# Last stage of a four-stage transformer block: rounding moved to ScalarE by a constant added in f32, maxima over groups of rows, x turned in f32

## The diff under test

- VectorE no longer rounds y and ScalarE no longer takes its absolute value. ScalarE adds 12582912 + 0x6600 to the scaled y in f32; the low 16 bits of the sum, read as fp16, are 1536 plus the rounded value. TensorE loads them as weights with a stride of two fp16 elements. The preparation sums w2 over its hidden features (16 matmuls and a copy), and one more matmul for each of the 4 tiles of a sequence subtracts 1536 times that sum.
- The running maximum of 16 chunks becomes 5 reductions over groups of rows of y (4, 4, 4, 2 and 2 chunks, each but the first with the maximum so far as one row more), with the absolute value taken in the reduction.
- x is turned by 16 f32 transposes per sequence in place of 32 fp16 ones; ScalarE writes the high part from PSUM, VectorE the low part. The earlier conversions (4 by ScalarE, 4 by GpSimd) are gone.
- GpSimd adds the left tap of 10 chunks, before 7.
- After the last pass ScalarE rounds, and all 4 tiles are accumulated together in 4 banks instead of 2 and then 2.

```diff
+HALF_ONES = 1536.0
+ROUND16 = ROUND + 0x6600
...
+                act.wait_ge(col_done, 1)
+                act.activation(colsum, psum[:, 0, :], ACT.Copy).then_inc(col_stored, 1)
+
+            def tensor(pe):
+                pe.wait_ge(rounded, 1)
+                for m in range(MH):
+                    last = pe.matmul(psum[:, 0, :], ones16, w2[:, m, :], start=(m == 0), stop=(m == MH - 1))
+                last.then_inc(col_done, 1)
...
+                pool.memset(minus12, -HALF_ONES / P).then_inc(steps16, 1)
...
+            GROUPS = [4, 4, 4, 2, 2]
+            ends = [sum(GROUPS[:i + 1]) for i in range(len(GROUPS))]
+            row = [m + sum(1 for e in ends if e <= m) for m in range(MH)]
+            y = s.cut([MH + len(GROUPS) - 1, SEQ], F32)
+            YC, LB, FB = 5, 2, 4
...
-            YC, LB, FB = 6, 2, 4
...
-            by_pool = [3, 4, 5, 6, 8, 12, 13]
+            by_pool = [2, 3, 4, 5, 6, 7, 9, 10, 12, 13]
...
                 def turn_x(seq, t, ahead):
...
-                    pe.wait_ge(xl_done, START + seq * NT + t + 1)
-                    for half, src in enumerate((xh, xl)):
-                        for k in range(KC):
-                            last = pe.transpose(bank16(6 + t % 2)[:, half * KC + k, :], src[:, t, k * P:(k + 1) * P], id16[:])
+                    pe.wait_ge(xd_done, START + seq * NT + t + 1)
+                    for k in range(KC):
+                        last = pe.transpose(psum[:, 6 + t % 2, k * P:(k + 1) * P], xn[:, t, k * P:(k + 1) * P], id32[:])
...
+                def project(to, m, t):
+
+                    if m == 0:
+                        pe.matmul(to, w["minus12"], w["colsum"], start=True, stop=False)
+                    ins = pe.matmul(to, z16[:, m, t * P:(t + 1) * P, 0], w["w2"][:, m, :], start=False,
+                                    stop=(m == MH - 1))
...
-                for t0 in (0, 2):
-                    for m in range(MH):
-                        second(NSEQ, m, t0)
+                pe.wait_ge(conv3, START + NSEQ * MH)
+                for m in range(MH):
+                    pe.wait_ge(hq_done, START + (NSEQ - 1) * MH + m + 1)
+                    for t in range(NT):
+                        project(psum[:, t, :], m, t)
...
-                def hi(seq, t):
-                    act.wait_ge(xd_done, START + seq * NT + t + 1)
-                    act.activation(xh[:, t, :], xn[:, t, :], ACT.Copy).then_inc(xh_done, 1)
...
-                    act.activation(xT[:, :, t * P:(t + 1) * P], bank16(6 + t % 2), ACT.Copy).then_inc(misc_free, 1)
+                    act.activation(xT[:, 0, :, t * P:(t + 1) * P],
+                                   psum[:, 6 + t % 2, :].rearrange("p (k n) -> p k n", k=KC), ACT.Copy).then_inc(x_hi, 1)
+
+                def round_y(b, m):
+                    act.wait_ge(scaled, START + (b - 1) * MH + m + 1)
+                    if m == 0 and not (isinstance(b, int) and b == 1):
+                        act.wait_ge(out_done, START + (b - 1) * NT)
+                    act.activation(z[:, m, :], y[:, row[m], :], ACT.Identity, bias=w["round16"]).then_inc(hq_done, 1)
...
-                            act.activation(ab[:, m % 2, :], y[:, m, :], ACT.Abs).then_inc(absd, 1)
...
+                def store_x_lo(seq, t):
+                    dve.wait_ge(x_hi, START + seq * NT + t + 1)
+                    dve.tensor_tensor(xT[:, 1, :, t * P:(t + 1) * P],
+                                      psum[:, 6 + t % 2, :].rearrange("p (k n) -> p k n", k=KC),
+                                      xT[:, 0, :, t * P:(t + 1) * P], ALU.subtract).then_inc(misc_free, 1)
...
                 def maximum(b, m):
...
-                        dve.tensor_tensor(amax, amax, ab[:, m % 2, :], ALU.max).then_inc(maxed, 1)
+                    if m + 1 not in ends:
+                        return
...
+                    first, to = row[m - GROUPS[g] + 1] - (1 if g else 0), amax if m == MH - 1 else y[:, row[m] + 1, :]
+                    dve.tensor_reduce(to, y[:, first:row[m] + 1, :].rearrange("p m n -> p n m"), AX_X, ALU.max,
+                                      apply_absolute_value=True).then_inc(maxed, 1)
...
-                def round_y(b, m):
...
-                    dve.tensor_scalar(hq[:, m, :], y[:, m, :], ROUND, ROUND, ALU.add, ALU.subtract).then_inc(hq_done, 1)
...
-                def lo(seq, t):
-                    pool.wait_ge(xh_done, START + seq * NT + t + 1)
-                    pool.tensor_tensor(xl[:, t, :], xn[:, t, :], xh[:, t, :], ALU.subtract).then_inc(xl_done, 1)
```

More of the change, by code:

```diff
@@ L1319, in prepare_ffn1 @@
             dq, roundc = consts[:, 92:94], consts[:, 94:95]
-            got, summed, steps, all_sums, up = (sem(f"prep_ffn1_{n}") for n in
-                                                ("loaded", "summed", "steps", "all_sums", "rounded_up"))
-            early, small = sem("prep_ffn1_early"), sem("prep_ffn1_conv")
+            got, summed, steps, all_sums, up, rounded, col_done, col_stored = (sem(f"prep_ffn1_{n}") for n in (
+                "loaded", "summed", "steps", "all_sums", "rounded_up", "rounded", "column_sums", "column_sums_stored"))
+            early, small, steps16 = sem("prep_ffn1_early"), sem("prep_ffn1_conv"), sem("prep_ffn1_constants")
+            spare = Space(ctxT[:].rearrange("p a c n -> p (a c n)"), 2 * 2 * CC * NSEQ * NKEY)
+            colsum, ones16, minus12 = spare.cut([DM], F16), spare.cut([P], F16), spare.cut([P], F16)
+            round16, holder16 = spare.cut([1], F32), spare.cut([1], F32)
             def source(i):
@@ L1385, in vector @@
                 step(dve.memset(roundc, ROUND))
+                dve.wait_ge(steps16, 3)
                 ahead["x_statistics"](dve)
@@ L1400, in vector @@
                     step(dve.tensor_scalar(result(i), result(i), -1.0, None, ALU.max))
+                dve.memset(holder16, 0.0).then_inc(rounded, 1)
+                dve.wait_ge(col_stored, 1)
             parts["sync"].append(sync)
-            for e, f in zip(ENGINES[1:4], (gpsimd, scalar, vector)):
+            for e, f in zip(ENGINES[1:], (gpsimd, scalar, vector, tensor)):
                 parts[e].append(f)
             ahead["ffn1"] = sync_early
-            return dict(w1=w1, w2=w2, cw=cw, cb=cb, dq=dq, roundc=roundc)
+            return dict(w1=w1, w2=w2, cw=cw, cb=cb, dq=dq, roundc=roundc, colsum=colsum, minus12=minus12,
+                        round16=round16, spare=spare)
         def ffn1(w):
-            s, sw = work(), weights()
+            s, sw, sp = work(), weights(), w["spare"]
+            z16 = s.cut([MH, SEQ, 2], F16)
+            s.at = 0
+            z = s.cut([MH, SEQ], F32)
+            xn = s.cut([NT, DM], F32)
+            GROUPS = [4, 4, 4, 2, 2]
[3 more added lines that the diff above has]
+            YC, LB, FB = 5, 2, 4
+            lb = s.cut([LB, SEQ], F32)
             sw.at = 4 * KC * HID
-            hq = sw.cut([MH, SEQ], F16)
-            xh = sw.cut([NT, DM], F16)
+            xT = sw.cut([2, KC, SEQ], F16)
+            yc = sw.cut([YC, SEQ], F32)
             diag_s = sw.cut([NT, P], F32)
@@ L1419, in ffn1 @@
             ax, sx, aa, rx, hm, hs, ho, hr = (sw.cut([NT], F32) for _ in range(8))
[L1420 to L1423, removed]
-            YC, LB, FB = 6, 2, 4
[L1425 to L1428, removed]
+            amax, s_b = sw.cut([SEQ], F32), sp.cut([SEQ], F32)
+            (normed, ax_done, scales, sx_done, x_up, xd_done, x_hi, fc_done, conv1, left, added, conv2,
+             conv3, silu, maxed, misc_done, misc_free, hscale, diag_s_done, scaled, hq_done,
              out_done, out_free) = (counter(f"ffn1_{n}") for n in (
-                 "normed", "x_max", "x_scale_steps", "x_scale", "x_rounded_up", "x_dequantised", "x_hi", "x_lo",
+                 "normed", "x_max", "x_scale_steps", "x_scale", "x_rounded_up", "x_dequantised", "x_hi",
                  "fc_computed", "conv_mid", "left_scaled", "conv_left_added", "conv_left", "conv_right", "silu",
-                 "abs", "maxed", "misc_computed", "misc_evacuated", "h_scale_steps", "diag_s",
+                 "maxed", "misc_computed", "misc_evacuated", "h_scale_steps", "diag_s",
                  "y_scaled", "hq", "out_computed", "out_evacuated"))
@@ L1527, in second @@
                     for t in (t0, t0 + 1):
[L1528 to L1531, removed]
+                        project(psum[:, FB + t % 2, :], m, t)
                 def body(part, b):
@@ L1539, in body @@
                         for n in range(2 * KC):
-                            last = pe.matmul(psum[:, m % FB, :], w["w1"][:, n % KC, m * P:(m + 1) * P], xT[:, n, :],
+                            last = pe.matmul(psum[:, m % FB, :], w["w1"][:, n % KC, m * P:(m + 1) * P], xT[:, n // KC, n % KC, :],
                                              start=(n == 0), stop=(n == 2 * KC - 1))
@@ L1576, in round_up, with round_last @@
                                        scale=sx[:, t:t + 1]).then_inc(x_up, 1)
-                def hi(seq, t):
```

(57 more changed lines are left out.)

36 lines of the change are left out of this document (11 added, 25 removed).

## What the kernel has to compute

```python
def act_quant(x):
    scale = 127.0 / jnp.clip(jnp.max(jnp.abs(x), axis=-1, keepdims=True), 1e-05)
    return jnp.clip(jnp.round(x * scale), -128, 127) / scale
def weight_quant(w):
    scale = 1.0 / jnp.clip(jnp.mean(jnp.abs(w)), 1e-05)
    return jnp.clip(jnp.round(w * scale), -1, 1) / scale
...
h = bit_linear(x, w1)                # act_quant(x) @ weight_quant(w1).T, 512 -> 2048
h = depthwise_conv1d(h.transpose(0, 2, 1), conv_w, conv_b)   # 3 taps along the sequence
h = jax.nn.silu(h.transpose(0, 2, 1))
return bit_linear(h, w2)             # act_quant(h) @ weight_quant(w2).T, 2048 -> 512
```

## Where the time went without the edit

| what | value |
|---|---|
| time, median of 3 | 2595.93 us |
| span of the profiled execution | 2600.6 us |
| the profiled execution's busy time, whole span | PE 80%, PEld 44%, DVE 59%, ACT 50%, POOL 28% |
| last stage, from the first transpose of x | 2053.7 us to the end |
| copy of the scales to SBUF (L1669), once per pass | x8, first at 2115.1 us, last at 2564.9 us |
| chain from the last of these copies to the end | 35.7 us |

### Profiler output for the unedited kernel

How to read it: one execution, slowest core, us unless ns; L and a number is a source line. 1 busy time by engine, 2 the same in 40 slices (tenths; PEclk the granted TensorE clock), 3 DMA queues, 4 the chain that set the end, 5 groups by cost and what they waited for, 6 DMA issues and landing times. The chain is left out here.

```text
span 2600.6 us, 42678 instructions
## 1 busy us (share of the span) xinstructions
PE 2073.2 (80%) x15880; PEld 1153.1 (44%) x15880; DVE 1531.9 (59%) x2512; ACT 1291.2 (50%) x1746; POOL 719.5 (28%) x651
## 2 busy tenths in 40 slices
PE   2589898999885799999998488888887367777776
PEld 2266556655663344444443255555554123333332
DVE  6355545554546644444444555555554789999997
ACT  2265436543654533333332355666565666666662
POOL 0043324331430011111100022222222155555563
PEclk9999999999996799999999699989898689999997
DMA  7000000000011100000000200000000000000000
GB/s 261 1 2 2 2 2 2 2 2 2 2 66 68 41 1 0 0 0 0 0 0 15 99 2 0 0 0 0 0 0 34 0 1 17 16 16 16 16 16 33
DMA packets 22113, 47.67 MB, mean 18 GB/s; under 512 B 4449, under 2 KB 4450, under 8 KB 20578
## 3 DMA queue, kind: packets, MB, share of 16 engines
q1 hardware_dynamic: 22002, 46.02, 4.8%
HBM read 37.63 MB, written 8.39 MB: 18 GB/s over the span
## 5 line engine op out<-in xcount | busy, mean ns | idle before, releaser
L689 ACT ACTIVATE work_mem<-psum 77x2048 f16<-77x2048 f16 x128 | 238.7, 1865 | 98.3 <-PE psum L586 98.2
L552 PE MATMUL psum<-work_mem,w_mem 128*128 128x512 f16 x1152 | 262.2, 385 | 30.9 <-DVE work_mem L739 16.7
L834 POOL TENSOR_TENSOR work_mem<-work_mem 128x616 f16<-128x616 f32 x128 | 174.1, 1360 | 399.8 <-ACT work_mem L678 399.8
L615 PE MATMUL psum<-w_mem,work_mem 128*128 128x512 f16 x1152 | 274.4, 395 | 1.6 <-DVE work_mem L786 1.5
L1540 PE MATMUL psum<-work_mem,w_mem 128*128 128x512 f16 x1024 | 250.0, 395 | 6.8 <-DVE work_mem L1706 5.7
L1189 PE MATMUL psum<-w_mem,work_mem 128*128 128x512 f16 x1024 | 235.3, 393 | 17.0 <-DVE work_mem L1245 17.0
L1175 PE MATMUL psum<-work_mem,w_mem 128*128 128x512 f16 x1024 | 242.3, 379 | 0.0
L1528 PE MATMUL psum<-w_mem 128*128 128x512 f16 x512 | 139.4, 398 | 111.9 <-DVE w_mem L1676 98.8
L845 POOL TENSOR_TENSOR work_mem<-work_mem 128x512 f16<-128x512 f32 (+1 forms) x128 | 117.8, 920 | 347.6 <-ACT work_mem L696 347.6
L749 DVE SCALAR_TENSOR_TENSOR work_mem<-psum,consts,work_mem 128x512 f16<-128x512 f32 x96 | 67.7, 746 | 240.5 <-ACT work_mem L668 240.5
L1770 POOL TENSOR_TENSOR work_mem<-work_mem 128x512 f32<-128x512 f32 x120 | 165.0, 1401 | 120.2 <-DVE work_mem L1669 120.2
(11 more groups left out here) (239 smaller groups left out, 3955.9 us busy)
## 6 DMA issues: line engine op xcount, KB each, us to landing
x_sb<-in_x SPq DMA_DIRECT2D x8, 1024.0 KB, 14.3
out_x<-x_sb SPq DMA_DIRECT2D x8, 1024.0 KB, 4.3
w_mem<-in_w_fc SPq DMA_DIRECT2D x1, 4096.0 KB, 14.6
work_mem<-in_w_proj SPq DMA_DIRECT2D x1, 4096.0 KB, 13.8
work_mem<-in_w2T SPq DMA_DIRECT2D x4, 1024.0 KB, 10.7
work_mem<-in_L_wkv SPq DMA_DIRECT2D x1, 3072.0 KB, 14.0
w_mem<-in_w1T SPq DMA_DIRECT2D x3, 1024.0 KB, 7.6
work_mem<-in_L_wq SPq DMA_DIRECT2D x1, 2048.0 KB, 7.7
```

Of the source, the lines that this page charges most:

```text
L552: last = pe.matmul(psum[:, bank_of[q_group[p]] + i, :], wq[:, wi, k, j * P:(j + 1) * P], xT[:, xi * KC + k, :], start=(n == 0), stop=(n == ...
L615: last = pe.matmul(psum[:, 7, :], oT[:, oi, c, :], wo[:, wi, c, :], start=(n == 0), stop=(n == 3 * OC - 1))
L689: act.activation(eT[0:NKEY, :, :, :].rearrange("p a h n -> p (a h) n"), bank16(2, 2)[0:NKEY], ACT.Copy).then_inc(plan.evacuated["g1"], 1)
L834: pool.tensor_tensor(el[:, u % 2], e, eh[:, u % 2], ALU.subtract).then_inc(ssplit, 1)
```

## Forecast, written ahead of the run

No engine bounds alone; GpSimd's chain was expected to set the pass. Seven passes -60 us, first pass -5, tail -8, preparation +8, start -4: -69 us in sum, giving 2527 us, between 2490 and 2562.

## Measured

The kernel now needs 1.0% more time.

The changed kernel takes 2625.25 us (median of 4 runs, 2614.2 to 2629.22) against 2595.53 us before (4 runs). The ratio is 1.0101, with an interval of 1.0076 to 1.0126: 1% slower.

What follows compares the result with a forecast made beforehand.

Steps and rivals of the forecast that it cites:

- That VectorE loses work: Steady pass of the last stage: VectorE loses rounding and maxima (28 us), gains reductions (11 to 13 us); about 61 to 47 us.
- That no engine is the bound alone and GpSimd's chain sets the middle of the pass: Steady pass: after the scales, 16 scalings with 8 left taps between them on GpSimd take 34 us.
- That only matmuls and transposes follow, 14.5 us, and then 6 us to the next scales: End of a pass: second matmuls after the last rounding, with transposes, 14.5 us; about 6 us until scales; pass 55 to 56.
- The forecast for seven passes: First to last copy of the scales, 449.8 us before: 8.5 us less a pass, 60 us less over seven.
- The first pass: First pass of the last stage: it loses the absolute values, 5 us less.
- That the strided forms could be slow: Passes: strided weight loads 0.2 us more per matmul, reductions twice the time; pass 66 us, kernel 2610 us; slower had 0.05.
- The tail, the start and the preparation: Both ends of the kernel: tail saves 8 us, preparation adds 8 us, start without two conversions gives 4 us back.

## Review

### Why the prediction was wrong

The forecast was 2527 us, 2.7% faster; the kernel became 1.0% slower (2625.25 against 2595.53 us). In the last stage each pass multiplies one sequence with w1; meanwhile GpSimd scales the hidden layer y of the sequence before, and TensorE multiplies it, rounded, with w2. The main cause of the outcome is the end of each such pass. There the change put two new things into VectorE's fixed order, ahead of what TensorE needs next: the low parts of the turned x, and maxima as a few long reductions. From its last matmul with w1 to the next scales a pass took 24.3 us in place of 15.5, while the part ahead of it became 5.5 us shorter. In six passes TensorE waited 20.7 us for the low parts and 20.0 us for the last reductions; before, x was turned without a wait, and ahead of the transposes of the maxima 7.0 us stood. It also waited 19.2 us for right taps, where it had waited 0. Moving only the last two reductions of a pass ahead of two low parts, with no instruction added or taken away, brought the kernel to 2596.6 us, 0.9993 of the time before: as much as the whole measured loss.

The table has the mean of six passes, cut at the end of the last matmul with w1 (us):

| kernel | scales to last matmul with w1 | from there to the next scales | one pass | time of the kernel |
|---|---|---|---|---|
| before | 50.2 | 15.5 | 65.7 | 2595.53 |
| changed | 44.7 | 24.3 | 69.1 | 2625.25 |
| two last reductions ahead of two low parts | 45.7 | 19.4 | 65.1 | 2596.6 |
| maxima as before | 44.6 | 19.5 | 64.1 | 2586.0 |
| left taps of 7 chunks on GpSimd, as before | 40.0 | 25.2 | 65.2 | 2592.83 |
| turning of x as before | 44.9 | 17.8 | 62.7 | 2585.18 |
| maxima and turning as before | 45.1 | 19.0 | 64.2 | 2586.57 |
| maxima, turning and taps as before | 42.4 | 19.0 | 61.4 | 2562.24 |

**That VectorE loses work: right, its size off.** The forecast was 61 to 47 us a pass. It went from 62.9 to 56.0 us (377.34 and 336.07 us over six passes). Rounding and maxima took 27.5 us a pass, as forecast (28). Most of the difference is the reductions: 11 to 13 us were expected, at the rate of a contiguous row, and they took 16.8 us. A reduction over 3 rows took 1.91 us, but over 4 rows 3.77 and over 5 rows 4.6 us. Another 1.4 us a pass is the dequantisation of x (24 of 0.82 us in six passes, before 0.48). TensorE's work was put too low as well: near 48 us a pass were forecast, 51.3 us were measured, and 49.0 us before the change.

**That no engine is the bound alone and GpSimd's chain sets the middle of the pass: right.** From the scales to the last scaling 34 us were forecast, and 37.0 us were measured, with a wait of 4.2 us for ScalarE among them. With three left taps fewer it took 29.4 us, TensorE's wait for rounded y fell from 45.7 to 21.3 us in six passes, and the kernel took 2592.83 us. The forecast had these taps in its 34 us and as 2.2 us taken off VectorE, and did not weigh one against the other; between the scalings they cost about 32 us of the kernel (2625.25 to 2592.83).

**That only matmuls and transposes follow, 14.5 us, and then 6 us to the next scales: the step that failed.** The forecast set 20.5 us from the last scaling to the next scales; it took 32.1 us (69.1 us a pass less 37.0). Before the change it had taken 31.7 us (65.7 less 34.0), so the forecast needed this stretch to lose 11 us, and it lost nothing. In this stretch the forecast followed TensorE's instructions alone. It counted VectorE's low parts as 3 us of work and the reductions as a sum, and did not ask where they stand. In the trace of the changed kernel a low part waits for ScalarE's high part, which waits for a transpose, which waits for the low part two tiles earlier, and these stood behind a reduction of 4.6 us; the last two reductions stood behind the fourth low part. In one pass VectorE sat idle for 3.15 us ahead of that low part, although the input of the reductions was there. With the two reductions moved the stretch took 28.1 us, and with x turned as before 25.7 us, at the same 37.0 us ahead of it. So up to 6.4 of the 11.6 us that the forecast lacked are shown to come from the turning and the order around it; what sets the rest is open. The Trainium skill says in "PSUM — Partial Sum Buffer", section "Engine vs sequencer instructions", that VectorE's queue is strictly first in, first out; the trace agrees: the reductions start at 2326.0 us, directly after the low part, though their input was there at 2320.2 us.

The forecast for seven passes was 60 us less, and they took 22.5 us more. The first pass, which neither scales nor rounds, was forecast 5 us shorter, for the absolute values that ScalarE no longer takes, and became 8.6 us longer. The absolute values did not set its length: with them and the maxima as before it took 59.1 us and not 64.7 (56.1 before the change). So most of its growth too goes with the reductions.

**That the strided forms could be slow: half right.** The strongest way to the other side was told as slow strided weight loads together with reductions at twice the time, 66 us a pass and 2610 us. That sum takes only the passes: with the 9 us that the forecast itself takes off at the first pass and the two ends it would have been about 2600 us. The weight loads take 98 ns, as they did from contiguous rows, and no wait of TensorE is put down to them. The reductions took about 1.4 times the estimate.

**The tail, the start and the preparation: right to about 1.5 us.** From the last scales to the end it takes 26.3 us, before 35.7 (forecast 8 less, measured 9.4); no run undid the tail alone. Preparation and start cost 4.6 us more (forecast 4); the 16 matmuls of the sum over w2 take 6.29 us on a TensorE that had been idle, 0.39 us each.

**What the parts are worth.** With the maxima undone the kernel took 2586.0 us, with the turning of x undone 2585.18 us, with both 2586.57 us: not additive. With both undone TensorE waits in six passes 53.5 us for rounded y and 15.8 us for VectorE to empty the banks of the second matmul. With the taps undone as well it took 2562.24 us, 0.9856 of the time before. So rounding by ScalarE and the tail in four banks, taken together, are a gain, and the other three parts took it back. Neither was run alone, and all these kernels keep five buffers for the convolution's results where the kernel before had six; what that does was not run. Two waits for VectorE remain, for right taps (18.3 us) and for the addition to x (15.7 us); whether another order removes them was not tried.

### What to carry to other kernels

When work leaves the bounding engine, price the next chain by the order of instructions on every engine that it passes through, not by sums: an instruction that must wait for another engine (here the low part) holds back everything behind it in its queue, ready or not. Put what is ready ahead of what waits for a round trip, and keep long instructions out of places where another engine waits for short ones; a reduction of 4.6 us in place of four maxima of 0.8 us saved ScalarE its absolute values and cost TensorE time. An engine with much idle time (GpSimd, 58% busy in the passes before) can still be the one on the path at the moment where work is added to it.

### What the runs showed of the hardware that was not expected

- The strided maximum does not cost by element alone. Rows lie 2048 bytes apart and the reduced axis is the short one. Three rows of 512 took 1.90 to 1.91 us (1.24 ns an element), four rows 3.64 to 3.78 us (1.78 to 1.84 ns), five rows 4.50 to 4.63 us (1.76 to 1.81 ns), in every pass. GpSimd and ScalarE at work beside them do not explain the step: the four rows that took 3.64 us ran with both nearly idle, and eight of the reductions of five rows with GpSimd idle. Groups that read at most three rows would by these times cost about a third less an element, an estimate that was not run.
- The granted clock can fall after a wait, and the wait then costs more than its length. In one pass of the changed kernel TensorE had waited 2.36 us for a low part; the granted clock then went from 1.00 to 0.50 (1.2 GHz in place of 2.4), and 8 matmuls took 3.24 us where the next 8 took 1.89 us. Over the six passes it makes little difference: the mean granted clock was 0.96 before the change and 0.95 after. Windows of the kernel after there:

```profile
2319.00:2321.00 2.00, 0.74 (x6) 0.62 (x7) 1.73 (x3) 0.69 (x2) 0.00 (x0) 1.00 0.00 0
2321.00:2323.00 2.00, 2.00 (x7) 0.74 (x6) 0.69 (x1) 0.54 (x1) 0.00 (x0) 0.53 0.00 0
2323.00:2324.00 1.00, 1.00 (x5) 0.53 (x4) 0.00 (x0) 0.00 (x0) 0.00 (x0) 0.50 0.00 0
2325.00:2327.00 2.00, 1.48 (x7) 0.49 (x5) 1.58 (x2) 0.39 (x1) 0.00 (x0) 1.00 0.00 0
```

- VectorE's dequantisation of x (128x512, SBUF to SBUF) took 473 to 489 ns before and up to 1493 ns after the change (median 485 ns). After the change the 13 of 32 that GpSimd worked beside took 804 to 1493 ns, the other 19 took 473 to 487 ns; before it GpSimd touched only one of the 32. Two of them took 2.21 us together, from 2299.40 us, while GpSimd scaled and added without a pause. The Trainium skill says in "SBUF — State Buffer", section "SBUF: two separate sides", that VectorE and GpSimd share one pair of ports under an exclusive lock; these times agree with it, and no run here isolates it.
